# GpSimd's order, score weights inside the feed-forward, and unread products in waits, in a two-layer transformer kernel

### Which function is being tuned?

```python
x = x + _L0_xattn_ref(_layernorm(x), ctx_512, Wq, Wkv_expand, Wout)      # 16 heads of 32, causal
x = x + _L0_ffn_ref(_layernorm(x), W1, W2)                               # 512 -> 2048 -> 512, quantised
x = x + _L1_xattn_ref(_layernorm(x), ctx_512, Wq, w_kc_q, w_kc_kv, W_qr, W_kr, Wo)
x = x + _L1_ffn_ref(_layernorm(x), router_w, down_w, up_w)               # 8 experts, 2 chosen
# in _L1_xattn_ref, 16 heads:
q_hk  = (hidden_q @ Wq.T).reshape(b, s, H, K)
q_big = jnp.einsum('bshk,hkq->bshq', q_hk, w_kc_q)
q_r   = jnp.einsum('bshq,hqr->bhsr', q_big, W_qr)
```

### What does the change do?

In the first attention VectorE makes three of the four low parts of wq and GpSimd one (two and two before); GpSimd makes the deviations of batch 3 between the two halves of the low part of wo, not behind all four; 18 unread products stand behind the second transposed tile; and three steps "fill" are added. In the feed-forward the products midT, their copy, transposes and the copy to mid are made in the last tile's step in place of unread products. score_weights begins with AT; the load of wo is issued without waiting, and the split of kr moves from the end to behind the third AT copy.

```diff
 FIRST0 = [["S0", "proj2'", "proj3'", "lnt0~", "lnt1~", "v0'", "v1'"],
-          ["S1", "proj0", "proj1", "T0"],
-          ["S2", "v0", "pv0", "proj2", "T1"],
+          ["S1", "proj0", "proj1", "T0", "fill1"],
+          ["S2", "v0", "pv0", "proj2", "fill2", "T1"],
...
-MEANS0 = {(2, 1): [...], (5, 2): [...]}
+MEANS0 = {(2, 1): [...], (5, 2): [...],
+          (7, 1): ["S1", "pv3'", "out0'", "T0", "fill3"]}
...
                     if kind == "lnt":
                         turn_y(b, i, out)
+                        if (b, i) == (0, TPB - 1):
+                            keep_busy(18)
...
-                for c in range(DC // 2, DC):
+                for c in range(DC - 1, DC):
                     pool.wait_ge(wq_hi, c + 1)
                     pool.tensor_tensor(wq_l[:, c, :], ...).then_inc(wq_lo_pool, 1)
...
                     normalise(b, 1)
                     if b == 0:
-                        for c in range(DC):
+                        for c in range(DC // 2):
                             split_wo(c)
                     if b + 3 < B:
                         deviations(b + 3)
+                    if b == 0:
+                        for c in range(DC // 2, DC):
+                            split_wo(c)
...
-                for c in range(DC // 2):
+                for c in range(DC - 1):
                     dve.wait_ge(wq_hi, c + 1)
                     dve.tensor_tensor(wq_l[:, c, :], ...).then_inc(wq_lo, 1)
...
+                def multiply_weights(g):
+                    _, kcq, wqr, _ = ahead
+                    pe.wait_ge(silued, 2 * TILES)
+                    pe.wait_ge(ahead_in, 4 * DMA)
+                    for p in range(g * PB, (g + 1) * PB):
+                        out = up[:, p * P:(p + 1) * P]
+                        for c in range(3):
+                            for i in range(2):
+                                last = pe.matmul(out[i * R1:(i + 1) * R1, :], wqr[:, 2 * p + i, c, :], kcq[:, 2 * p + i, c, :],
+                                                 start=c == 0, stop=c == 2, tile_position=(0, i * R1))
+                    last.then_inc(midT_made, 1)
+
+                def turn_weights(g):
+                    pe.wait_ge(midT_moved, g + 1)
+                    for p in range(g * PB, (g + 1) * PB):
+                        last = pe.transpose(up[:, (PAIRS + p) * P:(PAIRS + p + 1) * P], midT[:, p, :], ident[:, :])
+                    last.then_inc(mid_made, 1)
...
                     if t == TILES - 1:
-                        awake(t, 5)
+                        multiply_weights(0)
                     ...
                     if t == TILES - 1:
-                        awake(t, 2)
+                        multiply_weights(1)
                     ...
                 all_steps(pe, step)
-                awake(TILES, 8)
+                for g in range(2):
+                    turn_weights(g)
+                awake(TILES, 4)
...
...
-                sp.wait_ge(midT_made, 2)
                 for dst, src, arrived in loads[1]:
                     sp.dma_start(dst, src).then_inc(arrived, DMA)
...
-                keep_awake(pe, banks[0][:, :], identb[:, :], ..., 10)
+                keep_awake(pe, banks[0][:, :], identb[:, :], ..., 6)
...
                 for p in range(PAIRS):
                     act.wait_ge(AT_made, p + 1)
                     act.activation(AT[:, p, :], banks[2 + p % 2][:, :], ACT.Copy).then_inc(AT_moved, 1)
+                    if p == 2:
+                        act.wait_ge(kr_in, DMA)
+                        act.activation(kr_h[:, :], kr[:, :], ACT.Copy).then_inc(kr_hi, 1)
                     if p >= PB:
                         split_weight(p - PB)
                 for n in range(DC, 2 * DC):
                     split_weight(n)
-                act.wait_ge(kr_in, DMA)
-                act.activation(kr_h[:, :], kr[:, :], ACT.Copy).then_inc(kr_hi, 1)
...
```

More of the change, by code:

```diff
@@ L187 @@
 FIRST0 = [["S0", "proj2'", "proj3'", "lnt0~", "lnt1~", "v0'", "v1'"],
-          ["S1", "proj0", "proj1", "T0"],
-          ["S2", "v0", "pv0", "proj2", "T1"],
+          ["S1", "proj0", "proj1", "T0", "fill1"],
+          ["S2", "v0", "pv0", "proj2", "fill2", "T1"],
           ["S3", "lnt0+", "lnt1+", "v1", "pv1", "proj3", "T2"]]
 END0 = ["fill0", "pv2'", "T3'", "pv3'", "out0'", "xt0", "xt1", "out1'"]
-MEANS0 = {(2, 1): ["S1", "pv3'", "proj1", "out0'", "mean0", "T0"], (5, 2): ["S2", "v0", "out1'", "pv0", "mean1", "proj2", "T1"]}
+MEANS0 = {(2, 1): ["S1", "pv3'", "proj1", "out0'", "mean0", "T0"], (5, 2): ["S2", "v0", "out1'", "pv0", "mean1", "proj2", "T1"],
+          (7, 1): ["S1", "pv3'", "out0'", "T0", "fill3"]}
 BANKS0 = 4
@@ L331, in _ @@
                 load_context(3)
-                sp.wait_ge(wq_lo, DC // 2)
-                sp.wait_ge(wq_lo_pool, DC // 2)
+                sp.wait_ge(wq_lo, DC - 1)
+                sp.wait_ge(wq_lo_pool, 1)
                 sp.wait_ge(y_turned, 1)
@@ L413, in project @@
                         if b == 0:
-                            pe.wait_ge(wq_lo, DC // 2)
-                            pe.wait_ge(wq_lo_pool, DC // 2)
+                            pe.wait_ge(wq_lo, DC - 1)
+                            pe.wait_ge(wq_lo_pool, 1)
                     cols = slice(i * P, (i + 1) * P)
@@ L1041, in _, with layer0_feed_forward @@
                 add_output(B - 1, 1)
-def layer0_feed_forward(nc, io, X, mv, rstd, identb, w1, w2, mean, early, ahead, ahead_in):
+def layer0_feed_forward(nc, io, X, mv, rstd, ident, identb, w1, w2, mean, early, ahead, ahead_in, midT, mid):
     with Memory(nc, "b") as m:
@@ L1067, in layer0_feed_forward @@
         h_turned, h_copied, downed, added = m.sem("h_turned"), m.sem("h_copied"), m.sem("downed"), m.sem("added")
-        HALF = FC // 2
+        midT_made, midT_moved, mid_made = m.sem("midT_made"), m.sem("midT_moved"), m.sem("mid_made")
+        HALF, PB = FC // 2, D // P
         def all_steps(eng, step):
@@ L1166, in _ @@
                 all_steps(act, step)
+                for g in range(2):
+                    act.wait_ge(midT_made, g + 1)
+                    act.activation(midT[:, g * PB:(g + 1) * PB, :], up[:, g * D:(g + 1) * D].rearrange("p (h r) -> p h r", h=PB),
+                                   ACT.Copy).then_inc(midT_moved, 1)
+                for g in range(2):
+                    act.wait_ge(mid_made, g + 1)
+                    act.activation(mid[:, 2 * g * PB:2 * (g + 1) * PB, :],
+                                   up[:, (2 + g) * D:(3 + g) * D].rearrange("p (h r) -> p h r", r=R1), ACT.Copy)
             @block.gpsimd
@@ L1246, in _, with score_weights @@
                 new_stats(TILES - 1)
-def score_weights(nc, A_h, A_l, ahead, ahead_in, ident, identb, loads, kr, kr_h, kr_l, kr_in, tokens_and_context):
+def score_weights(nc, A_h, A_l, ahead, mid, ident, identb, loads, kr, kr_h, kr_l, kr_in, tokens_and_context):
     with Memory(nc, "cw") as w:
-        wq, kcq, wqr, _ = ahead
-        midT = w.sb("midT", [P, PAIRS, P])
-        mid = w.sb("mid", [P, H1, R1])
+        wq = ahead[0]
         AT = w.sb("AT", [P, PAIRS, D])
@@ L1263, in score_weights @@
         turned = [w.ps(f"turned{i}", [P, D]) for i in range(4)]
-        midT_made, midT_moved, mid_made, mid_moved = w.sem("midT_made"), w.sem("midT_moved"), w.sem("mid_made"), w.sem("mid_moved")
         AT_made, AT_moved, A_made, A_hi, A_lo, kr_hi = (
@@ L1282, in _ @@
             def _(pe):
[L1283 to L1296, removed]
                 def turn_weight(n):
@@ L1307, in _ @@
                 for p in range(PAIRS):
-                    pe.wait_ge(mid_moved, p // PB + 1)
                     if p >= 2:
@@ L1318, in _ @@
                     turn_weight(n)
-                keep_awake(pe, banks[0][:, :], identb[:, :], identb[:, :].unsqueeze(1).broadcast_to([P, 4, P]), 10)
+                keep_awake(pe, banks[0][:, :], identb[:, :], identb[:, :].unsqueeze(1).broadcast_to([P, 4, P]), 6)
             @block.scalar
             def _(act):
[L1323 to L1330, removed]
                 def split_weight(n):
@@ L1342, in _ @@
                     split_weight(n)
-                act.wait_ge(kr_in, DMA)
-                act.activation(kr_h[:, :], kr[:, :], ACT.Copy).then_inc(kr_hi, 1)
             @block.vector
             def _(dve):
+                dve.wait_ge(kr_hi, 1)
+                dve.tensor_tensor(kr_l[:, :], kr[:, :], f32(kr_h[:, :]), ALU.subtract)
                 for n in range(2 * DC):
@@ L1352, in _, with layer1_attention @@
                                       ALU.subtract).then_inc(A_lo, 1)
-                dve.wait_ge(kr_hi, 1)
-                dve.tensor_tensor(kr_l[:, :], kr[:, :], f32(kr_h[:, :]), ALU.subtract)
-def layer1_attention(nc, io, X, mv, rstd, ident, identb, store, ahead, ahead_in, expert_raw, expert_in, first):
+def layer1_attention(nc, io, X, mv, rstd, ident, identb, store, ahead, mid, expert_raw, expert_in, first):
     with Memory(nc, "c") as m:
@@ L1398, in layer1_attention @@
```

(7 more changed lines are left out.)

### What does the profiler show before the change?

One profiled execution on the slowest core, in us unless ns is written; L12 is line 12 of the kernel. 1 busy time (PEld: TensorE's weight loads), 2 busy tenths in 40 slices (PEclk: granted clock), 3 DMA queues, 4 the chain that ended last, 5 costly groups with the idle time before them and its releaser, 6 DMA issues. The chain is left out here.

```text
span 1021.7 us, 20814 instructions
## 1 busy us (share of the span) xinstructions
PE 977.4 (96%) x7844; PEld 765.8 (75%) x7862; DVE 755.4 (74%) x1654; ACT 630.7 (62%) x1689; POOL 314.7 (31%) x374
## 2 busy tenths in 40 slices
PE   7789999998799999999999999999999999999997
PEld 6667778876545555557888888888888888888786
DVE  6768899778779987276767677676676776767677
ACT  5668888788578787465554555555555555555452
POOL 5766777555444330520020020200202002000461
PEclk9989999999999999999999999999999999999999
DMA  8130121000092000620000000000000000000013
GB/s 291 51 131 3 48 81 52 2 2 2 7 288 99 1 1 1 217 73 1 1 21 1 1 22 1 21 2 1 22 1 21 2 1 1 1 1 1 1 42 124
DMA packets 20130, 41.91 MB, mean 41 GB/s; under 512 B 1216, under 2 KB 4544, under 8 KB 19520
## 3 DMA queue, kind: packets, MB, share of 16 engines
q1 hardware_dynamic: 20032, 40.59, 11.8%
HBM read 36.39 MB, written 4.19 MB: 40 GB/s over the span
## 5 line engine op out<-in xcount | busy, mean ns | idle before, releaser
L1642 ACT ACTIVATE c_h<-c_bank_b 128x512 fp32r<-128x512 f32 x64 | 38.3, 598 | 158.0 <-PE c_bank_b L1554 158.0
L696 POOL TENSOR_TENSOR a_probs<-a_probs,a_inv 128x256 f32<-128x256 f32 (+1 forms) x128 | 109.6, 884 | 65.4 <-DVE a_inv L801 65.1
L1656 ACT ACTIVATE probs<-c_score,c_neg_max 128x256 f32<-128x256 f32 x256 | 119.2, 480 | 9.8 <-DVE c_neg_max L1736 9.7
L1726 DVE TENSOR_TENSOR c_l<-c_bank_b,c_h 128x512 fp32r<-128x512 f32 x64 | 44.3, 692 | 103.5 <-ACT c_h L1642 103.5
L556 ACT ACTIVATE a_probs<-a_s,a_neg_max 128x128 f32<-128x128 f32 (+1 forms) x256 | 104.4, 435 | 25.5 <-DVE a_neg_max L783 25.4
L45 PE MATMUL c_acc<-VO_h,c_l 128*128 128x512 f32 x256 | 101.7, 397 | 1.4 <-DVE c_l L1726 1.4
L1647 ACT ACTIVATE c_pT_h<-c_turn 128x512 fp32r<-128x512 f32 x128 | 69.6, 597 | 50.3 <-PE c_turn L1544 50.3
L47 PE MATMUL c_acc<-VO_h,c_h 128*128 128x512 f32 x256 | 100.6, 393 | 0.0
L46 PE MATMUL c_acc<-VO_l,c_h 128*128 128x512 f32 x256 | 100.0, 391 | 0.0
L1375 POOL TENSOR_TENSOR c_ctx_raw<-c_ctx_raw,c_table 128x1024 f32<-128x1024 f32 x8 | 19.0, 2378 | 224.2 <-PE c_bank_b L1554 211.3
L1731 DVE TENSOR_TENSOR c_pT_l<-c_turn,c_pT_h 128x512 fp32r<-128x512 f32 x128 | 81.9, 681 | 1.4 <-ACT c_pT_h L1647 1.4
(11 more groups left out here) (296 smaller groups left out, 2863.3 us busy)
## 6 DMA issues: line engine op xcount, KB each, us to landing
w_raw<-in_w SPq DMA_DIRECT2D x8, 1024.0 KB, 5.5
wq<-in_wq SPq DMA_DIRECT2D x1, 4096.0 KB, 23.7
c_ctx_raw<-in_ctx SPq DMA_DIRECT2D x8, 512.0 KB, 3.3
wo<-in_wo SPq DMA_DIRECT2D x1, 4096.0 KB, 13.8
out<-g_x SPq DMA_DIRECT2D x16, 256.0 KB, 2.0
g_x<-in_x SPq DMA_DIRECT2D x7, 512.0 KB, 7.1
wq_raw<-in_wq SPq DMA_DIRECT2D x4, 256.0 KB, 5.3
a_ctx_raw<-in_ctxT SPq DMA_DIRECT2D x8, 128.0 KB, 2.8
```

The costliest lines, as they stand in the source:

```text
L696: last = pool.tensor_tensor(p, p, inv[:, pair, q, :].unsqueeze(2).broadcast_to([P, 2, (q + 1) * P]), ALU.mult)
L1656: last = act.activation(probs[p % 2][:, i, :], score[h][:, t, :], ACT.Exp, bias=neg_max[:, i:i + 1], accum_out=sums[:, i:i + 1])
```

### How fast was the old version?

| what | before |
|---|---|
| median of 3 runs (lowest to highest) | 1026.72 us (1024.16 to 1026.83) |
| the profiled execution, its span | 1023.56 us, 1021.7 us |
| busy share of PE, DVE, ACT, POOL | 96%, 74%, 62%, 31% |
| granted TensorE clock, whole span | 0.993 |
| granted clock at 14 to 16, 36 to 40, 56 to 60, 60 to 64 us | 0.50, 0.57, 0.62, 0.52 |
| PE busy at 250 to 255 us | 5.00 of 5 us |
| feed-forward: last down product ends, block ends | 414.46, 416.5 us |
| score_weights: third copy of cw_AT starts on ACT | 426.31 us (0.60 us long) |
| score_weights: kr's load issued, its copy to kr_h starts on ACT | 417.42, 436.24 us |
| second attention's first PE instruction | 438.87 us |

### What happened to the run time?

The kernel now needs 0.61% more time.

The changed kernel took 1032.25 us (median of 9 runs, 1027.02 to 1034.13) beside 1026.17 us for the kernel before (median of 9, 1022.94 to 1027.54). The ratio is 1.0061 with a 95% interval of 1.0043 to 1.0079: it is slower, by some 6 us.

A forecast was written before the change was run, and what follows sets the result against it. TensorE was taken to bound most of the span, except the first attention's first 65 us and the seam. The terms -5.5 + 1 + 0 made -4.5 us, about 1022 us, 8 times in 10 between 1017 and 1026.5 us.

The forecast's parts named there:

- the gain of the first attention: First attention, first 65 us: earlier y and products in the first wait, partly absorbed by ScalarE's exponentials, save 5.5 us.
- GpSimd's deviations in its wait for wo_h: First attention: making the deviations during GpSimd's 4.52 us wait for wo_h brings y some 2.5 us forward.
- TensorE's first wait, filled with 18 products: First attention, TensorE's 2.98 us wait for weight residues: products written into it keep the clock and win some 1.5 us.
- a third low part of wq made by VectorE: First attention: giving VectorE the third weight residue saves only about 0.2 us, since yT_l comes last there too.
- The third filling: First attention, at about 252 us, where TensorE has no idle time: costs about 1 us.
- The seam between the feed-forward and the second attention: Feed-forward ends about 3.0 us later, 6.7 us between later products disappear, the kr wait eats the gain: 0 us net.
- a wait for kr eats the gain: Seam: ScalarE's copy stands before kr lands, so ScalarE and then TensorE wait, about 4.6 us with the copy.
- The other side: Kr wait halves TensorE's clock at the seam, ScalarE and VectorE swallow first attention's gain: near 1029 us; slower 0.08.

### Why was the prediction wrong?

It forecast 4.5 us less and the kernel took 6 us more. The main cause of the slowdown is the second filling (unread products between two steps of the first attention's batch 0), through the PSUM bank that it takes: without it the ratio to the kernel before fell from 1.0061 to 1.0028, with its bank taken but no product written it stayed at 1.0082, and added alone to the kernel before it made 1.0034.

- **The step that failed: the gain of the first attention, counted as 5.5 us, put the second filling at nothing.** Of the three added fillings the sum priced only the last. But four banks go round, and a bank is free only when the step four places back has been read, so a filling moves the waits of the next three steps by one place. In batch 0 the wait for c_l (the low part of the weighted values, from VectorE; 2.75 us) moved from the third to the second of the three turns of the probabilities and a wait for a_qk_l (the low part of a projection; 1.21 us) came on the third, behind which the next scores stand. In the changed kernel third and fourth scores were 13.3 us apart with the filling, products or not, and 10.5 us without it; they were 10.0 us apart before. An early gain of 1.87 us became a loss of 2.45 us. Added alone to the kernel before, the filling put them 11.9 us apart, and by batch 1 only 0.44 us of that was left; its profile has the rest in batch 7, at half clock, and by what path the step makes that kernel slow is not shown.
- **The same 5.5 us was too much without the fillings as well.** The amounts named for it, 2.5, 0.2 and 1.5 us, make 4.2; with the second and third filling and the place of the kr split taken back, the second scores of batch 1 came 3.6 us ahead of the kernel before.
- **GpSimd's deviations in its wait for wo_h, forecast to bring y (the normalised tokens of a later batch) 2.5 us forward:** the move happened (that wait fell from 4.52 to 1.95 us), but in the changed kernel GpSimd then waited 5.95 us for the late scores, and TensorE's turns of y began 2.2 us later than before. With the three parts taken back they began 1.3 us earlier (56.83 against 58.12 us), as GpSimd still waited 2.15 us for VectorE's a_inv, a wait that it did not have before; TensorE waited 2.89 us for y against 3.00. So the term was mis-sized: 1.3 us for 2.5. The rest of the 3.6 us, some 2.3 us, came between y and the second scores, at full clock where the kernel before had 0.62 and 0.52 (56 to 64 us). That the clock held there was luck as far as is known: without the second filling alone it fell to 0.60 from 56 to 60 us, around a wait for y of 2.76 us.
- **TensorE's first wait, filled with 18 products, forecast to win about 1.7 us with a third low part of wq made by VectorE:** first scores 1.87 us earlier; the granted clock was 1.00 from 12 to 16 us (0.58 before).
- **The third filling, about 1 us:** 1.07 to 1.15 us.
- **The seam between the feed-forward and the second attention, forecast at 0 us net because a wait for kr eats the gain:** 0.2 us, but the reason is only half right. The feed-forward ended 3.1 us later (3.0 forecast); ScalarE spent 4.1 us on the wait for kr (3.03) and its copy (4.6 forecast, and 4.9 by the rows that it rests on), and TensorE waited 3.49 us for ScalarE. With the copy of kr put back at the end the stage took 16.5 us instead of 19.3. But there GpSimd's chain ended the stage, TensorE waited 0.93 us for wo and ran at half clock, and the first scores of the second attention stood 28.06 us behind the start of the stage, against 28.09. So the profile shows something else behind the wait for kr that eats the same gain. The ratio did fall to 1.0036, but its interval (1.0015 to 1.0057) overlaps that of the whole change; what the place of the copy costs in total stays open.
- **The other side was foreseen with the wrong price and place:** it named half clock at the seam and a swallowed gain, 1029 us. There was half clock at the seam, within the 0.2 us; the half clock that added time was in batches 0 and 7 and, in the profiled execution, the last 12 us.

With the second and third filling and the place of the kr split taken back, the kernel ran at 0.9992 (0.9978 to 1.0006) of the kernel before, so these three together account for the slowdown. The first filling, the 18 products and the work moved between the engines and into the feed-forward stayed in that kernel.

Over the runs with a recorded clock the kernel before had a mean of 0.9913 (34 runs) and the changed kernel 0.9857 (9 runs). The difference, 0.0056 of the span, is 5.8 us of clock, that is 11.5 us more at half clock: an estimate, worth up to 5.8 us where TensorE sets the pace. Part of that follows from the moved wait (0.50 from 44 to 52 us, full before). For the part in batch 7 it is open whether the change makes it more frequent: of eight profiled kernels six ran at half clock there, also the one with the three parts taken back, and the kernel before and the one with the bank alone did not.

### What carries over to other kernels?

Where buffers go round in the order of a list, an entry without any use is not free: with four buffers it moves the waits of the next three steps by one place, and a wait may land ahead of more dependent work. Before putting unread products into a wait, write down which reader each following step then waits for, or give the products a buffer outside the rotation, as the 18 products in the first wait had. And before moving a copy up on its engine, compare the landing of its input with the moment at which the engine gets there: here 1.1 us of work moved from an end into the middle of a chain cost a wait of 3.03 us. Then ask what waits behind: in the trace with the copy back at the end, the next load and half clock took all of the 2.8 us that the stage had gained.

### What was not expected of the hardware?

The same gap cost the clock in one kernel's execution and not in another's. Behind the first scores of batch 7 the kernel before and the changed kernel issue the same instructions at the same distances, 2.47 us apart, up to a wait for ScalarE's a_probs. Its end in the kernel before and in the changed kernel:

```profile
245.27 0.33 PE L389 MATMUL a_s<-a_qk_h,a_qk_l 32*128 32x128 f32 x4 [2.36 <-ACT a_probs L556]
...
247.74 0.48 PE L390 MATMUL a_s<-a_qk_h,a_qk_l 32*128 32x128 f32 x4 [2.35 <-ACT a_probs L559]
```

Windows of the kernel before over that stretch, clock third from the end:

```profile
243.50:246.50 3.00, 1.23 (x44) 1.00 (x48) 2.28 (x5) 3.00 (x12) 2.18 (x4) 1.00 0.00 0
246.50:254.00 7.50, 6.44 (x81) 5.00 (x82) 5.29 (x13) 6.41 (x21) 4.98 (x6) 1.00 0.01 3
```

TensorE is busy 1.23 of 3 us there and keeps 2.4 GHz; in the changed kernel it is busy 1.26 of 3 us (246 to 249 us) and runs at 1.2 GHz for the next 8 us, for a loss of 0.7 us up to the second scores and 3.2 to 3.3 us from there to the third. In the kernel in which the second filling takes its bank but writes nothing, the gap is 2.35 us too, and the clock held. The Trainium skill, "TensorE: Matmul & The Clock Gate", section "What's actually happening", says that the gate's timing is not reset when a kernel starts and that the same kernel therefore shows different numbers of slow products from run to run. These traces fit that, with 0.77 and 0.50 against 1.00 around and behind the same gap, but they are of different kernels, and none was profiled twice. So a single profile shows which gaps can cost the clock, and not how often they do.

GpSimd's subtraction for kv_l took 2.20 us when VectorE's for kr_l ran beside it (442.35 to 443.58 us) and 1.27 us in the kernel before, where it ran beside shorter ones. That the two get in each other's way was not tested.
